# Seven-column box sums of the last stage: all four additions on VectorE, none on GpSimd

## The diff under test

Pair and quad are issued by VectorE, right before six and seven, with the same shapes, buffers and semaphores. GpSimd only clears the pads of `y` and does nothing in the last stage.

```diff
@@ @block.gpsimd
             nc.gpsimd.memset(y, 0.0).then_inc(pads_zero, 1)
-
-            def units(m, par, half, last):
-                for k in range(UNITS):
-                    s = (par * UNITS + k) % 2
-                    n = CG * B * XP
-                    flat = [t.rearrange("p a x -> p (a x)") for t in (y[:, k], s2[:, s], s4[:, s])]
-
-                    pool.wait_ge(yw_ready, m * UNITS + (k + 1))
-                    pool.wait_ge(rest_done, m * UNITS + (k + 1))
-                    pool.sem_inc(passed, 1)
-                    nc.gpsimd.tensor_tensor(flat[1][:, 0:n - 1], flat[0][:, 0:n - 1], flat[0][:, 1:n], ALU.add).then_inc(pair_ready, 1)
-                    pool.wait_ge(pair_ready, m * UNITS + (k + 1))
-                    pool.sem_inc(passed, 1)
-                    nc.gpsimd.tensor_tensor(flat[2][:, 0:n - 3], flat[1][:, 0:n - 3], flat[1][:, 2:n - 1], ALU.add).then_inc(quad_ready, 1)
-
-            supergroups(pool, units)
@@ box_sums(u, s, k) of VectorE
                 pair, quad, one = (t.rearrange("p a x -> p (a x)") for t in (s2[:, s], s4[:, s], y[:, k]))
+                dve.wait_ge(yw_ready, u + 1)
+                dve.sem_inc(passed, 1)
+                V.tensor_tensor(pair[:, 0:n - 1], one[:, 0:n - 1], one[:, 1:n], ALU.add).then_inc(pair_ready, 1)
+                dve.wait_ge(pair_ready, u + 1)
+                dve.sem_inc(passed, 1)
+                V.tensor_tensor(quad[:, 0:n - 3], pair[:, 0:n - 3], pair[:, 2:n - 1], ALU.add).then_inc(quad_ready, 1)
                 dve.wait_ge(quad_ready, u + 1)
                 dve.sem_inc(passed, 1)
                 V.tensor_tensor(quad[:, 0:n - 5], quad[:, 0:n - 5], pair[:, 4:n - 1], ALU.add).then_inc(six_ready, 1)
```

## The computation

```python
kern = gamma[None] * (xr * Nx) + beta[None]          # xr = gate[image, channel] * w_mix[channel, 7x7]
out = conv_general_dilated(x_flat, w_flat, window_strides=(1, 1), padding=[(3, 3), (3, 3)],
                           feature_group_count=b * c, ...)
x = x + out                                          # x_flat is the group-normed x
```

## The kernel as it stood

| | |
|---|---|
| Time, median of 3 runs | 8000.72 us (7979.16 to 8022.54) |
| Profiled execution, its own time / span | 8026.6 / 8024.8 us |
| Mean granted TensorE clock | 0.942 |
| Busy: TensorE, VectorE, ScalarE, GpSimd | 86%, 85%, 65%, 63% |
| L703 GpSimd pair, 128x2143 | x120, 566.1 us, mean 4718 ns |
| L706 GpSimd quad, 128x2141 | x120, 543.6 us, mean 4530 ns |
| L1575 VectorE six, 128x2139 | x120, 312.5 us, mean 2604 ns |
| L1578 VectorE seven, 128x2138 | x120, 446.7 us, mean 3723 ns |
| L1592 VectorE adds banks, 128x2048 | x120, 274.8 us, mean 2290 ns |
| L1250 TensorE, 34560 matmul records (288 a unit) | 1338.8 us |

### One profiled run, no edit

How to read it: one execution, slowest core, us unless ns; L and a number is a source line. 1 busy time by engine, 2 the same in 40 slices (tenths; PEclk the granted TensorE clock), 3 DMA queues, 4 the chain that set the end, 5 groups by cost and what they waited for, 6 DMA issues and landing times.

```text
span 8024.8 us, 176318 instructions
## 1 busy us (share of the span) xinstructions
PE 6880.3 (86%) x61474; PEld 3738.0 (47%) x61474; DVE 6781.2 (85%) x5964; ACT 5217.9 (65%) x8705; POOL 5074.8 (63%) x1851
## 2 busy tenths in 40 slices
PE   4999997979999889899997989999979777878787
PEld 2555554435555444455554444555544344444343
DVE  5999997979999979799998879999978666656565
ACT  2777774448777743687786337777854466666665
POOL 3988892049888800798896018888930366767665
PEclk7999998989999999999998989999989898989899
DMA  5111104921111079111111861111127576777666
GB/s 198 41 48 45 47 37 150 310 88 45 48 45 45 32 230 283 43 48 45 45 47 62 271 208 44 48 45 47 40 92 240 146 163 152 172 160 169 155 155 133
DMA packets 673638, 887.03 MB, mean 111 GB/s; under 512 B 51184, under 2 KB 458736, under 8 KB 655856
## 3 DMA queue, kind: packets, MB, share of 16 engines
q1 hardware_dynamic: 672880, 877.51, 37.1%
HBM read 569.03 MB, written 308.28 MB: 109 GB/s over the span
## 4 chain that ended last, share of the span: by engine, by line
issue 40%; DVE 28%; PE 22%; ACT 4%; POOL 3%; DVEq 1%; DMA 1%; ACTq 1%; SPq 0%; POOLq 0%
DVE ps L1367 13%; PE ps L1250 11%; PE ps L1171 4%; PE ps L1045 3%; DVE arena L1578 2%; DVE arena L1486 2%; DVE arena L1367 2%; DVE arena L1492 2%; DVE arena L1499 2%; DVE arena L1477 2%; DVE arena L1575 1%; PE ps L1058 1%; DVE rstd L1471 1%; ACT arena L964 1%; POOL arena L703 1%
## 5 line engine op out<-in xcount | busy, mean ns | idle before, releaser
L1367 DVE SCALAR_TENSOR_TENSOR ps<-arena,dw,ps 128x1024 f32<-128x1024 f32 (+1 forms) x3136 | 3801.3, 1275 | 195.2 <-ACT ps L781 178.5
L1045 PE MATMUL ps<-arena 128*128 128x512 f32 x6912 | 3162.2, 598 | 80.3 <-ACT arena L770 63.2
L671 POOL TENSOR_TENSOR arena<-arena 128x1024 f32<-128x1024 f32 (+1 forms) x1024 | 2406.0, 2350 | 497.2 <-ACT arena L792 434.4
L1045 PEld LDWEIGHTS ps<-arena 128*128 128x128 f32 x6912 | 1251.8, 192 | 1335.7 <-issue 1216.1
L1250 PE MATMUL ps<-arena 32*26 32x512 f32 x34560 | 1338.8, 650 | 342.8 <-issue 224.3
L1250 PEld LDWEIGHTS ps<-arena 32*26 32x26 f32 x34560 | 709.1, 102 | 972.4 <-issue 769.7
L1171 PE MATMUL ps<-arena 128*128 128x512 f32 x2304 | 1052.0, 603 | 5.5 <-ACT arena L903 5.5
L770 ACT ACTIVATE arena<-ps,bias_u 128x512 f32<-128x512 f32 x1152 | 782.7, 680 | 342.2 <-PE ps L1045 341.4
L792 ACT ACTIVATE arena<-arena,dw 128x1024 f32<-128x1024 f32 (+1 forms) x768 | 873.0, 1137 | 159.5 <-POOL arena L671 159.1
L703 POOL TENSOR_TENSOR arena<-arena 128x2143 f32<-128x2143 f32 x120 | 566.1, 4718 | 559.6 <-ACT arena L964 554.8
L643 POOL TENSOR_TENSOR var<-sqm,mu 128x128 f32<-128x128 f32 x64 | 29.3, 458 | 1403.3 <-ACT mu L742 1403.3
(11 more groups left out here) (142 smaller groups left out, 7373.6 us busy)
## 6 DMA issues: line engine op xcount, KB each, us to landing
arena<-in_x SPq DMA_DIRECT2D x224, 768.0 KB, 5.7
arena<-x_scratch SPq DMA_DIRECT2D x480, 256.0 KB, 4.9
arena<-in_x SPq DMA_DIRECT2D x64, 1536.0 KB, 6.4
arena<-v_scratch SPq DMA_DIRECT2D x128, 768.0 KB, 6.5
x_scratch<-arena SPq DMA_DIRECT2D x384, 256.0 KB, 3.2
v_scratch<-arena SPq DMA_DIRECT2D x180, 512.0 KB, 2.6
out<-arena SPq DMA_DIRECT2D x1536, 52.0 KB
arena<-in_toep SPq DMA_DIRECT2D x96, 364.0 KB, 6.2
```

The source lines that it names most:

```text
L671: nc.gpsimd.tensor_tensor(acc, acc, part, ALU.add).then_inc(pool_step, 1)
L1045: ins = mm(ps[:, 4 + t % 2, :], wc[:, k, P * m:P * (m + 1)], xin[:, odd, k, TILE * j:TILE * (j + 1)], start=(k == 0), stop=(k == G - 1))
L1367: V.scalar_tensor_tensor(out=dst if last else acc, in0=ubuf[:, m, r0 + dy:r1 + dy, dx:dx + W], scalar=dw[:, m, 3 * dy + dx:3 * dy + dx + 1 ...
```

## Expected

The prediction took VectorE's serial loop through TensorE as the bound: banks 2.20, additions 10.1, boxes 1.61 to 2.44 us, taken as 14.7 us a unit; 0.85 us more times 120 units, about 100 us, gives 8100 us, range 8030 to 8180 us.

## Measured

The edit cost 1.9% of the run time.

The kernel became slower: 8187.84 us median of 4 runs (8179.76 to 8194.35), against 8011.63 us (7979.16 to 8030.58) for the kernel before beside it. The ratio is 1.0194, with a 95% interval of 1.0156 to 1.0231. Applied to the 8000.72 us from which the forecast started, that is 8156 us; the median of 8187.84 us itself lies 8 us above the stated range.

What follows compares the result with a forecast made beforehand.

Steps and rivals of the forecast that it cites:

- Direction and main cause: Last stage: additions moved from GpSimd to VectorE become serial; 0.85 us more a unit, chance of slower by over 0.5% 0.78.
- The removed contention: Last stage, VectorE: one addition takes 2.39 us without GpSimd beside it, 5.82 us with it, counted as a gain.
- upper bound of 2.44 us: Last stage: from the last addition's end until boxes are done and VectorE begins again, 1.61 to 2.44 us.
- TensorE's stalls: Last stage: a TensorE stall for issue that outlasts its slack adds a few tenths a unit.
- its sum without stalls: Last stage, VectorE: banks 2.20 us, four additions 10.1, wait for boxes 1.61 to 2.44; 13.9 to 14.8 us a unit.
- slack that hides the stalls: Last stage: TensorE's 9 us for convolution and pick fits in the 12.4 us in which VectorE adds.
- the loop of waits that the forecast described: Last stage: VectorE adds banks, then makes the next seven-column sum, then waits for TensorE's boxes; 13.9 to 14.8 us.

## Afterwards

### Why the prediction was right, and which term was too small

- **Direction and main cause: right.** The forecast said that two additions moved from GpSimd to VectorE turn serial, as the banks of a unit are added before, and the seven-column sum of the next unit after, the round trip through TensorE. This is the main cause of the measured 1.9%. In the kernel after the change one round of VectorE takes 2.2 us for the banks, 10.0 us for the four additions and 1.6 to 2.5 us of waiting for the boxes matmuls, 14.6 us in the mean of the units inside TensorE's loop, against 13.2 us before. With the same four additions on VectorE, only issued one unit ahead of the banks, the kernel took 7938.67 us, a ratio of 0.985 to the kernel before, where the change gave 1.019. With one of the four additions left out it took 7932.39 us, also 0.985.
- **Not VectorE's total work.** VectorE was 77% busy after the change, and 89% busy in the 7938.67 us version. It was the order that cost time, not the amount.
- **The removed contention: right.** The forecast counted it as a gain that one addition takes 2.39 us without GpSimd beside it and 5.82 us with it, and after the change all 480 additions took 2.39 us. An addition with two SBUF inputs on VectorE and one on GpSimd did not share the time, they took turns: one of VectorE that started 0.2 us behind one of GpSimd took 5.8 us instead of 2.4. GPSIMD Engine Reference, section Key points, in the Trainium skill, says that GpSimd shares its SBUF interfaces with VectorE and contends with VectorE's instructions that have two SBUF inputs; the traces agree, and the banks addition, which has one input in PSUM, kept its 2.29 us beside GpSimd. With pair alone back on GpSimd the kernel took 8259.11 us, a ratio of 1.026, slower than the change: the collision fell on an addition of VectorE in 113 of 120 units and cost 3.0 us a unit in the mean, more than the 2.5 us of the addition saved.
- **The lower clock is a consequence.** The granted clock of the last stage fell from 0.91 to 0.84, a mixture of 2.4 and 1.2 GHz. TensorE waits for the seven-column sum in 89 of 120 units (39 before), and boxes that follow such a wait often run at the lower level: 32 records in 2.01 us, 1.16 us at full clock. The forecast allowed for this with its upper bound of 2.44 us for VectorE's wait until boxes are done; that wait was 1.6 to 1.8 us in 28 units and 2.4 to 2.6 us in 36. At 0.86 us for each of the 36, an estimate from these rows, the lower level costs about 31 us of the stage there (11 us before, with 13 such units). So the clock adds to the loss, but follows from the waits: in the 7938.67 us version, with the same additions, it was 0.92 again.
- **The step that was too small: TensorE's stalls, called "a few tenths a unit".** The forecast took 14.7 us a unit in all, 0.85 us more than before; the stage took 15.4, 1.55 us more. Seven of ten units took 14.35 us, as its sum without stalls gives (13.9 to 14.8 us). The other three took 16.3, 17.0 and 20.8 us, which spread over ten units is 1.1 us a unit for stalls. The longest, the unit over the jump back of TensorE's loop, grew from 17.3 to 20.8 us. TensorE stands idle after the last boxes of the loop body in both kernels, 4.3 us in the mean before and 4.1 us after. Before, 2.4 us of this were hidden in the mean, as the boxes ended ahead of the scaling that the next convolution needs; now the boxes are held by the sum and only 0.3 us are hidden. I had looked for slack that hides the stalls, and missed that the change moves the last matmul in front of the jump later, and so takes the hiding away. With the jump once in twenty units instead of ten the kernel took 8138.98 us, a ratio of 1.010 instead of 1.019, and the unit at the place without a jump took 14.1 us. The other two long units are the ones behind each change of supergroup; they stay long (16.3 to 17.3 us in the mean of a place) with or without a jump, and their cause is open.
- **The jump itself.** At one jump TensorE was idle 4.32 us with no wait for another engine (3.2 to 4.9 us over the 11 jumps), and where the jump was left out this idle time was not there. Runtime: NRT & Kernel Launch, section Instruction fetch mechanics, in the Trainium skill, says that a taken branch whose target is not in the instruction window forces a fetch of code before work can go on. The trace agrees in that the idle time comes with the jump; no row shows the fetch.
- **Size.** The forecast was 100 us slower, measured 176 us against the kernel before beside it (155 us by the ratio on 8000.72 us). Of the 15.8 us lost per ten units, 9.1 lie in the seven units that keep to the loop of waits that the forecast described (1.3 us each), 2.3 in the long unit in the middle of the body, 3.5 in the unit over the jump and 0.8 in the one behind it. Against this stands 17 us won once, which the forecast did not have: the first unit of the stage was ready earlier, as its four additions ran on VectorE alone. That the time by the ratio still lies inside the range owes something to this and to the width of the range, as the added time per unit was forecast at little more than half.

### What to carry to other kernels

Before moving work to an engine, write down the loop of waits in which that engine stands. An addition that runs ahead on a slow engine costs only the waits that it causes; the same addition put between two halves of a round trip counts in full, once a unit. If it must move, issue it ahead of the wait: here that order alone turned 1.9% slower into 1.5% faster.

Two engines that take turns at additions with two SBUF inputs should do so where neither is in the loop that binds; a half move can be worse than the whole, as 8259.11 us with one addition on GpSimd against about 8204 us with none (by its ratio, on the same chip) shows. And how much of a jump is hidden depends on when the work in front of it ends: look there too when a change moves that end.

### What the runs showed of the hardware

- Additions of two SBUF operands on VectorE and GpSimd excluded each other as whole instructions: 5.7 us instead of 2.39 us on VectorE, 5.68 instead of 3.76 us on GpSimd. In the kernel before, wherever two overlapped, VectorE's ended 2.2 us after GpSimd's or GpSimd's 3.6 to 3.7 us after VectorE's. The banks addition, with one operand in PSUM, took 2.289 to 2.292 us in all 120 units.
- A jump back of TensorE over a body of ten units (2880 matmul records and as many weight loads) came with 3.2 to 4.9 us of idle time in the kernel after, and 2.2 to 3.5 us with a body of twenty units; over that place, the time from unit to unit was 20.8 us with the jump in the kernel after, 14.1 us without it.
- Boxes of 32 records took 1.16 us or about 2.0 us, by the level of the clock. Of 14 that stand alone behind a wait for VectorE in the kernel after, 7 took 2.0 us, 6 took 1.16 to 1.34 us and one 1.71 us, after waits of 1.5 to 3.0 us.
